# Query blocks stacked in pairs, a new order inside the attention steps, and the router and top-two weights overlapped with their neighbours

### Which function is being tuned?

```python
x = x + _L0_xattn_ref(_layernorm(x), ctx, ctx, ...)      # 16 heads of 8, softmax(q k / sqrt(8)) v, projections
x = x + _L0_ffn_ref(_layernorm(x), gate_w, w1, w2)       # expert choice: softmax(x gate_w), top 32 tokens of each of 8 experts
x = x + _L1_xattn_ref(_layernorm(x), ctx, ctx, ...)      # recurrence over 128 steps:
    #   r = decay * r + kt * vt;  inp = (qt * r) @ Wi.T + bi;  gate = sigmoid(inp @ Wg.T + bg)
    #   blended = gate * state + (1.0 - gate) * inp
    #   state = tanh(blended @ A.T + inp @ Bm.T);  out = state @ Wo.T + bo
x = x + _L1_ffn_ref(_layernorm(x), ...)                  # attention on itself, 16 heads of 4, then 8 experts, top two:
    #   probs = softmax(mla_out @ router_w + router_b);  topw, topi = top_k(probs, 2)
    #   h1 = gelu(mla_out @ w1[e] + b1[e]);  h2 = h1 @ w2[e] + b2[e];  out = hs + 0.3 * sum(combine * h2)
x = x + _L2_xattn_ref(_layernorm(x), ctx, ctx, mask, ...)  # 16 heads of 8, masked
x = x + _L2_ffn_ref(_layernorm(x), ...)                  # shared expert and two hashed experts a token
x = x + _L3_xattn_ref(_layernorm(x), ctx, ctx, ...)      # differential: 32 sub-heads of 4, a1 - lam * a2
x = x + _L3_ffn_ref(_layernorm(x), ...)                  # eight zones, gelu(x @ Wa[e]) @ Wb[e], weights per sequence
```

### What was edited?

It has five parts.

- For heads of 4 (a1 and a3) two query blocks share one block of 32 rows: the selection matrix of the odd blocks is moved by 16 columns and added to the even ones on GpSimd, and the key matrices of odd blocks are loaded moved by 16 columns too, so that the other query block meets zeros. `q_stack` makes all query blocks at once, with half the products for heads of 4, and one copy of them instead of two in a3. The selection matrices arrive in runs of 224, 32 and 256 bytes.
- `step_16` of TensorE, ScalarE and VectorE is reordered: the transposition of x and the three dense products of a sequence are made at the end of a step instead of in its first half, three sequences ahead.
- In the recurrence ScalarE computes a second sigmoid (of the negated argument) for 1 - gate, and VectorE multiplies by it. The product on GpSimd and the subtraction on VectorE go.
- In the top-two mixture the making of the weights moves into the block of the experts' loop, the bias of a group is multiplied and added inside the loop, and the down product follows three experts behind the up product instead of two.
- The router of the expert choice normalises two groups ahead instead of one.

```diff
+    SHARED = 2 if hd == 4 else 1
+    NQ = nblk // SHARED
...
-        qst = sb("qst", [P, 2, nblk, P], F16)
+        qst = sb("qst", [P, 2, NQ, P], F16)
...
@@ -411,32 +413,32 @@
                     v = 1 - u
                     if not own and there(b, -3):
                         finish(b - 3, v)
+                    if masked and there(b, 2):
+                        q_masked(b + 2, u)
                     if there(b, 0):
                         following(b, u, 0)
                     if own and there(b, -3):
                         finish(b - 3, v)
-                    if masked and there(b, 2):
-                        mask_any(b + 2, u)
-                    if there(b, -2):
-                        divide(b - 2, u, 0, MOMENTS if b < B else LN)
-                    if not own and there(b, -3):
-                        statistics(b - 3)
-                    if masked and there(b, 2):
-                        q_masked(b + 2, u)
-                    if there(b, 1):
-                        following(b, u, 1)
                     if masked and there(b, 2):
                         k_low(b + 2, u)
                         v_bias(b + 2, u)
                         q_low(b + 2, u)
                     elif there(b, 2):
                         lows(b + 2, u)
-                    if b >= -1 and there(b, 3):
-                        normalise(b + 3, v)
-                        if masked:
-                            mask_keep(b + 3, v)
+                    if there(b, -2):
+                        divide(b - 2, u, 0, MOMENTS if b < B else LN)
+                    if not own and there(b, -3):
+                        statistics(b - 3)
+                    if there(b, 1):
+                        following(b, u, 1)
+                    if masked and there(b, 3):
+                        mask_any(b + 3, v)
                     if masked and there(b, 2):
                         mask_rows(b + 2, u)
+                    if b >= -2 and there(b, 4):
+                        normalise(b + 4, u)
+                        if masked:
+                            mask_keep(b + 4, u)
                     low_of_weights(dve, m, split, b)
 
                 def step_32(b, u):
...
-                def q_keep(b, half):
-                    act.wait_ge(qstack, NH * b + half + 1)
-                    wait(act, st_done, NP * (b - 2) + 2 * (half + 1))
-                    act.activation(qst[:, b % 2, 4 * half:4 * half + 4, :], stack_ps[:], ACT.Copy).then_inc(qst_ready, 1)
+                def q_keep(b):
+                    act.wait_ge(qstack, b + 1)
+                    wait(act, st_done, NP * (b - 1))
+                    act.activation(qst[:, b % 2], stack_ps[:, 0:NQ], ACT.Copy).then_inc(qst_ready, 1)
...
@@ -543,24 +545,21 @@
                     if own and there(b, -3):
                         m_keep(b - 3, v)
                     if there(b, 2):
-                        x_keep(b + 2, u)
+                        highs(b + 2, u)
                     if there(b, 0):
                         exp(b, u, 0)
                     if there(b, 1):
                         k_keep(b + 1, v, 0)
-                    if masked and there(b, 2):
-                        k_high(b + 2, u)
-                        q_high(b + 2, u)
-                    elif there(b, 2):
-                        highs(b + 2, u)
+                    if there(b, -1):
+                        u_keep(b - 1, 0)
+                    if there(b, -2):
+                        o_keep(b - 2, u)
+                    if there(b, 3):
+                        x_keep(b + 3, v)
                     if there(b, 0):
                         exp(b, u, 1)
-                    if there(b, -2):
-                        o_keep(b - 2, u)
-                    if there(b, -1):
-                        u_keep(b - 1, 0)
                     if there(b, 2):
-                        q_keep(b + 2, 0)
+                        q_keep(b + 2)
                     high_of_weights(act, m, split, b)
 
                 def step_32(b, u):
...
@@ -622,26 +619,26 @@
                     pe.matmul(in_ps[:, 3, 0:VW], src[:, u, :], m["mat"][f"{name}_v"][:, 0:VW], start=True, stop=True)\
                         .then_inc(kv_done, 1)
 
-                def stacked_before(b, half, which):
-                    if NH == 1:
-                        return b + 1 if which else b
-                    return 2 * (b + 1) if which else 2 * b
-
-                def stack(b, u, which, half):
-
-                    pe.wait_ge(klo if which else qlo, b + 1)
-                    if which:
-                        wait(pe, qst_ready, stacked_before(b, half, True))
-                        wait(pe, kst_ready, NH * b + half)
-                    else:
-                        wait(pe, kst_ready, stacked_before(b, half, False))
-                        wait(pe, qst_ready, NH * b + half)
-                    w = selk if which else selq
+                def k_stack(b, u, half):
+
+                    pe.wait_ge(klo, b + 1)
+                    wait(pe, qst_ready, b + 1)
+                    wait(pe, kst_ready, NH * b + half)
                     for blk in range(4):
                         c = 4 * half + blk
-                        pe.matmul(stack_ps[:, blk, :], w[:, 0, c, :], hi[:, u, int(which), :], start=True, stop=False)
-                        last = pe.matmul(stack_ps[:, blk, :], w[:, 1, c, :], lo[:, u, int(which), :], start=False, stop=True)
-                    last.then_inc(kstack if which else qstack, 1)
+                        pe.matmul(stack_ps[:, blk, :], selk[:, 0, c, :], hi[:, u, 1, :], start=True, stop=False)
+                        last = pe.matmul(stack_ps[:, blk, :], selk[:, 1, c, :], lo[:, u, 1, :], start=False, stop=True)
+                    last.then_inc(kstack, 1)
+
+                def q_stack(b, u):
+
+                    pe.wait_ge(qlo, b + 1)
+                    wait(pe, qst_ready, b)
+                    wait(pe, kst_ready, NH * b)
+                    for c in range(NQ):
+                        pe.matmul(stack_ps[:, c, :], selq[:, 0, c, :], hi[:, u, 0, :], start=True, stop=False)
+                        last = pe.matmul(stack_ps[:, c, :], selq[:, 1, c, :], lo[:, u, 0, :], start=False, stop=True)
+                    last.then_inc(qstack, 1)
 
                 def scores(to, by):
 
...
-                                last = pe.matmul(s_ps[:, i, j, :], qst[r, u, c, :], kst[r, u, c, :], start=first, stop=True,
+                                last = pe.matmul(s_ps[:, i, j, :], qst[r, u, c // SHARED, :], kst[r, u, c, :], start=first, stop=True,
...
@@ -740,29 +736,28 @@
                     v = 1 - u
                     if there(b, 0):
                         slot(b, u, 0)
-                    if there(b, 2):
-                        x_turn(b + 2, u)
-                    if there(b, 0):
                         less_maximum(b, 0)
                     if own and there(b, -3):
                         route(b - 3, v)
                     if there(b, -2):
                         turn_back(b - 2, 0)
                     if there(b, 1):
-                        stack(b + 1, v, True, 0)
-                    if there(b, 2):
-                        dense(b + 2, u)
+                        k_stack(b + 1, v, 0)
+                    if there(b, -1):
+                        values(b - 1, v, 0)
                     slot(b, u, 1)
+                    if there(b, 3):
+                        x_turn(b + 3, v)
+                    if there(b, -2):
+                        o_turn(b - 2, u)
                     if there(b, 0):
                         less_maximum(b, 1)
-                    if there(b, -2):
-                        o_turn(b - 2, u)
-                    if there(b, -1):
-                        values(b - 1, v, 0)
                     if there(b, 2):
-                        stack(b + 2, u, False, 0)
+                        q_stack(b + 2, u)
                     if there(b, -2):
                         project(b - 2, u)
+                    if there(b, 3):
+                        dense(b + 3, v)
 
                 def step_32(b, u):
                     v = 1 - u
...
-                    over_steps(pe, step_16, -2, B + 3)
+                    over_steps(pe, step_16, -3, B + 3)
...
-                    nc.gpsimd.tensor_tensor(gi[:, u], cols(gate, g), cols(inp, g), ALU.mult).then_inc(gi_ready, 1)
...
-                    dve.wait_ge(gi_ready, g + 1)
-                    dve.tensor_tensor(cols(rest, g), cols(inp, g), gi[:, u], ALU.subtract).then_inc(rest_ready, 1)
-
+                    dve.wait_ge(gate_ready, g + 1)
+                    dve.tensor_tensor(cols(rest, g), cols(inp, g), kept[:, u], ALU.mult).then_inc(rest_ready, 1)
...
-                    act.activation(cols(gate, g), g_ps[:], ACT.Sigmoid, bias=m["col"]["r_bg"]).then_inc(gate_ready, 1)
+                    act.activation(cols(gate, g), g_ps[:], ACT.Sigmoid, bias=m["col"]["r_bg"])
+                    wait(act, rest_ready, g - 1)
```

(173 more changed lines are left out.)

6 lines of the change are left out of this document (2 added, 4 removed).

### Where does the old version spend its time?

One profiled execution on the slowest core, in us unless ns is written; L12 is line 12 of the kernel. 1 busy time (PEld: TensorE's weight loads), 2 busy tenths in 40 slices (PEclk: granted clock), 3 DMA queues, 4 the chain that ended last, 5 costly groups with the idle time before them and its releaser, 6 DMA issues. The chain is left out here.

```text
span 1944.3 us, 67796 instructions
## 1 busy us (share of the span) xinstructions
PE 1659.3 (85%) x27632; PEld 1287.3 (66%) x27632; DVE 1264.4 (65%) x3300; ACT 1257.9 (65%) x2320; POOL 508.0 (26%) x734
## 2 busy tenths in 40 slices
PE   2999758875676999969996999988879999996998
PEld 2888647762333788847774667654458888875887
DVE  3788547757224576644455787767658888885565
ACT  2899427752223788829894666655458888872888
POOL 1122216664003122228884111122120000003000
PEclk9999859987897899979998999998889999996999
DMA  7000000000000000000000000000020000000000
GB/s 287 32 3 3 2 1 2 2 2 0 3 3 35 34 3 3 3 1 2 2 2 1 3 3 3 2 2 1 2 88 3 3 3 3 3 3 1 14 18 18
DMA packets 10003, 29.11 MB, mean 15 GB/s; under 512 B 2122, under 2 KB 6619, under 8 KB 8548
## 3 DMA queue, kind: packets, MB, share of 16 engines
q1 hardware_dynamic: 9268, 21.95, 3.0%
q10 hardware_dynamic: 432, 2.83, 0.4%
HBM read 22.68 MB, written 2.10 MB: 13 GB/s over the span
## 5 line engine op out<-in xcount | busy, mean ns | idle before, releaser
L354 DVE TENSOR_REDUCE a_mx<-a_s 128x8 f16<-128x1024 f32 x320 | 390.7, 1221 | 144.3 <-PE a_s L676 143.6
L516 ACT ACTIVATE big<-a_s 128x1024 f32<-128x1024 f32 x256 | 262.6, 1026 | 69.6 <-PE a_s L690 68.8
L236 POOL COPY a_vx<-a_v 128x128 f32<-128x128 f32 (+1 forms) x128 | 35.6, 278 | 633.4 <-issue 596.4
L690 PE MATMUL a_s<-negident,a_mx 128*128 128x128 f16 x2560 | 198.9, 221 | 0.0
L690 PEld LDWEIGHTS a_s<-negident,a_mx 128*128 128x128 f16 x2560 | 159.9, 100 | 22.5 <-issue 0.4
L1289 POOL TENSOR_TENSOR m_h_lo<-m_h,m_h_hi 128x512 f16<-128x512 f32 x128 | 145.7, 1160 | 54.3 <-ACT m_h_hi L1277 32.7
L676 PE MATMUL a_s<-a_kst,a_qst 32*128 32x128 f16 x2560 | 128.1, 218 | 18.8 <-ACT big L516 14.2
L704 PE MATMUL a_o<-big,a_vx 128*32 128x128 f32 x4096 | 138.4, 276 | 0.0
L1314 DVE SCALAR_TENSOR_TENSOR x_all<-m_z_ps,m_wgt_s,x_all 128x128 f32<-128x128 f32 x256 | 72.1, 344 | 90.8 <-PE m_z_ps L1245 90.5
L676 PEld LDWEIGHTS a_s<-a_kst,a_qst 32*128 32x128 f16 x2560 | 74.0, 93 | 85.8 <-issue 62.8
L684 PE MATMUL a_s<-a_qst,a_kst 32*128 32x128 f16 x2560 | 127.7, 218 | 0.7 <-DVE a_mx L354 0.6
(11 more groups left out here) (353 smaller groups left out, 5332.6 us busy)
## 6 DMA issues: line engine op xcount, KB each, us to landing
pool<-in_e_w SPq DMA_DIRECT2D x2, 2048.0 KB, 10.2
ctxT<-in_ctxT ACTq DMA_DIRECT2D x1, 2048.0 KB, 9.4
x_all<-in_x SPq DMA_DIRECT2D x4, 512.0 KB, 12.6
pool<-in_m_w SPq DMA_DIRECT2D x2, 1024.0 KB, 5.9
pool<-in_z_wa SPq DMA_DIRECT2D x1, 2048.0 KB, 8.0
pool<-in_z_wb SPq DMA_DIRECT2D x1, 2048.0 KB, 12.5
out<-z_o SPq DMA_DIRECT2D x32, 64.0 KB, 1.5
mats<-in_mats SPq DMA_DIRECT2D x1, 1472.0 KB
```

Source lines behind the costliest of these rows:

```text
L354: dve.tensor_reduce(mx[:, p % 2, :], s_ps[:, pair(p)].rearrange("p i j t -> p (i j) t"), AX.X, ALU.max).then_inc(mx_ready, 1)
L516: act.activation(pr[:, u if NH == 1 else p // 2, pair(p)], s_ps[:, pair(p)], ACT.Exp, scale=scale).then_inc(p_ready, 1)
L690: last = pe.matmul(s_ps[:, i, j, :], mx[:, p % 2, 4 * n + j:4 * n + j + 1].broadcast_to([P, P]), m["negident"][:], start=False, stop=True, ...
```

### What were the times without the change?

| | |
|---|---|
| time of the kernel, median of 3 (lowest to highest) | 1949.17 us (1946.4 to 1954.39) |
| the profiled execution: its time, its span | 1946.05 us, 1944.3 us |
| TensorE matmul, busy share of the span | 85% |
| VectorE, ScalarE, GpSimd | 65%, 65%, 26% |
| mean granted TensorE clock | 0.929 |

### What happened to the run time?

Run time went down by 3.9%.

The changed kernel takes 1875.45 us (median of 4, 1874.49 to 1875.76) against 1951.7 us of the kernel before in the same job: ratio 0.9612, 95% interval 0.9588 to 0.9636.

What follows compares the result with a forecast made beforehand. TensorE was taken to set the pace of the attentions and top-two experts, with serial stretches in the router and top-two weights. Terms 20 + 8 + 10 + 6 + 2 + 3 = 49 us, from 1949 to 1900 us, range 1878 to 1921.

Steps and rivals of the forecast that it cites:

- the order of the step: Reordered step of the attentions: only moves work that TensorE does anyway; 3 us less.
- the recurrence: Its gate part: a GpSimd product traded for a second sigmoid off VectorE's path; 2 us less.
- the top-two mixture: Weights and bias: first addition 23.7 us sooner, some 4 us more gained, bias products 7 us back; net 20 us less.
- the fourth attention: Its query stacks: half of 16 products a step go, 0.45 us a step, 14 us in all; 10 us counted.
- The attention on itself: Attention with own keys: four products a step fewer, 7 us at most; 6 us counted.
- the router: Normalisation a group ahead: period from 3.93 to about 2.7 us, 8 to 9 us less over seven groups.
- The strongest way to be slower: 96 smaller-attention steps wait 0.6 us more, selection copies cost 15 us: 73 us against 49, 1973 us; slower 0.02.

### Why was the prediction wrong?

The prediction added six terms to 49 us and a time of 1900 us; measured were 1875.45 us, a ratio of 0.9612, and 71 us between the two spans. The direction was right. Four of the six terms were mis-sized, three of them by more than a factor of two, and not all to the same side: the order of the step and the recurrence were taken 32 to 38 us too small, the top-two mixture and the fourth attention 17 us too large. That the sum came as near as it did is partly luck.

**The main cause: the order of the step and the recurrence were taken for small.** The new order in the three attentions with 16 heads was counted at 3 us, because TensorE was busy there all the time and would only do the same work in another sequence. With the old order put back alone the kernel took 1902.6 us, 27 us more (21 us between the profiled executions, 8.2 of them in the first and 12.6 in the masked attention). The step that failed is the reading of "busy": the ends of products are modelled, and TensorE, at 111.00 of 111 us busy, still lost 0.21 us more in a step of 5.56 us than in the new order, whose step is 5.33 us. The starts of its products show where. 0.10 us are one passage more from products of the whole array to products of 32 rows or columns (three a step instead of two, each some 0.10 us longer between starts than among equal products). 0.06 us are a wait of the scores' weight load for ScalarE's copy of the keys. 0.05 us are one f32 pair more right behind a selection stack (0.28 us instead of 0.22). The sizes are read from the starts; none of the three was altered by itself. The Trainium skill says in "TensorEngine Tiling (Array Packing)", Key Properties, that "Mode switching requires drain"; the starts agree with it: 0.10 us at each passage into the tiled products, 0.10 behind the scores, 0.11 behind the values, also where the scores (32*128) follow the values (128*32) directly. In the masked attention a plain wait went too: TensorE no longer waits 0.34 us a step for the low part of the queries, and the step fell from 7.77 to 7.47 us.

**The recurrence: 2 us predicted, 16.1 measured.** The term, a product on GpSimd traded for a second sigmoid off VectorE's path, had no row behind it; the timeline shows 14.2 us for two groups before, and 4.3 us a group after. With GpSimd's product and VectorE's subtraction put back alone the kernel took 1891.83 us, and the stage 190.7 us as before. Most of it is GpSimd slowing VectorE while it works: in the kernel before, VectorE's scans and subtractions take 9 us more than in the changed one, and its waits for GpSimd's product 6 us more. That the slowing is enough without any wait was shown by a kernel in which GpSimd makes the product for nobody: the stage took 13.5 us longer, and four scans of VectorE took 5.48 us instead of 1.38 while GpSimd worked. The Trainium skill lists in "GPSIMD Engine Reference", Specifications, that GpSimd shares its way to the on-chip memory with VectorE, in contention with VectorE's instructions in a 2-port mode or with two inputs there. The traces agree: scans and products with two such inputs and a `tensor_scalar` (0.29 to 1.13 us) are slowed; the reductions (0.42 us) and the reciprocal (0.35 us) with one input are not. That the `tensor_scalar` runs in a 2-port mode is not shown by a run.

**The top-two mixture: 20 us predicted, 10.9 measured.** The first addition of an expert was to come 23.7 us sooner, right behind weights made as fast as before (11 us). It came 15.1 us sooner, since doing the first experts beside the weights brings GpSimd's products beside VectorE's operations, and the weights then take 19.9 us to the first addition. With GpSimd held back until the weights were ready they took 10.9 us again. So some 9 of the 23.7 us went in the same contention that the recurrence had just lost. They cannot be had back by that delay, since the down products then wait for GpSimd: the first addition came 17.5 us behind the first reduction, and the stage gained 2.1 us. The rest of the term was nearly right: 3 us more were predicted for the loop behind the first addition (7 for the bias products less 4 for the up products made early), and it takes 176.9 us instead of 172.7. The bias products can be seen in it: every eighth addition comes 3.5 us behind the one before instead of 2.64, 7 us in eight groups.

**The fourth attention: 10 us predicted, 2.3 measured.** Half of the query products went, but they lay in an interval between two pairs of heads that another chain sets: scores, subtraction of the maxima, exponential, 2.28 us from one start to the next. TensorE's busy time in 200 us fell from 191.90 to 183.60 us, but what it no longer did it spent waiting for ScalarE's exponential (16.3 us in 20 steps instead of 7.5, which is the 0.45 us a step that the removed products took), and the step only went from 10.05 to 9.96 us (medians of 31 steps). Moving other work into the gap did not help: with 0.45 us of key products moved there from a full interval, that interval shrank by 0.42 us, TensorE then waited 0.44 us for VectorE's division, and the kernel took 1874.48 us, no change that can be told.

**The attention on itself and the router were about right.** 6 us were predicted for the attention's four products less a step; with them alone put back it took 6.9 us more. The stage is 11.0 us shorter in all, some 2.4 of them by the order; 1.7 us are not assigned. The router's period went from 3.93 to 2.45 us, where 2.7 was expected, and its stage is 10.8 us shorter for 8 to 9 expected: TensorE, busy all the time at a granted clock of 0.50, now sets it.

**The strongest way to be slower did not happen.** A kernel slowed by 0.6 us of waiting for an exponential in each of 96 steps, and by 15 us of selection matrices arriving in short pieces, was the rival. In the three attentions the exponentials' waits became shorter (in the first 7.9 to 2.2 us in 140 us), and the selection matrices in short pieces, 18831 packets in the program instead of 10003, hold nothing up: the first attention is 6.1 us shorter.

### What carries over to other kernels?

Do not take a busy share of 100% on TensorE for a floor: compare the starts of its products with their spacing in a run of equal ones, look at the waits of its weight loads too, and try to put the products that use a part of the array next to each other. Before work is laid beside VectorE's, look at what GpSimd does at that moment, and the other way round: two inputs on VectorE and a product on GpSimd cost both. Every term of a sum needs a row of its own stage; the one without, here the recurrence, was off by a factor of eight.

### What did the hardware show that was not expected?

- While GpSimd multiplies or subtracts, VectorE's operation on 128 x 256 f32 with two tensor inputs takes 1.26 us instead of 0.42, a scan over 128 x 128 up to 2.10 us instead of 0.40, and GpSimd's own product of gate and input up to 2.81 us, where it took 1.90 us at its shortest before; a reduction and a reciprocal keep their time.
- Passing from products of the whole array to products of 32 rows or columns makes TensorE's next start some 0.10 us later, and passing back 0.10 to 0.11 us, which the busy share does not show. From products of 32 columns directly to products of 32 rows it is 0.11 us as well, so such neighbours save one of the two passages.
